# A graph network's third stage: groups are weighed seven steps after their scoring instead of eight

### What is the reference?

```python
src, dst = (edge_index[0], edge_index[1])
x_src = x[src]
q = x[dst] @ Wq_w + Wq_bias
rel_emb = W_r.mean(axis=-1)[edge_type]
key_base = x_src @ Wk1 + rel_emb @ Wk2 + Wk_bias
key_rule = h_R @ Wk3
score_base = jnp.einsum('eo,eo->e', q, key_base)
score_rule = jnp.einsum('eo,ro->er', q, key_rule)
scores = (score_base[:, None] + score_rule) * scale
attn = jax.vmap(lambda s: _seg_softmax(s, dst, num_nodes), in_axes=1, out_axes=1)(scores)
mean_attn = attn.mean(axis=1)
for r in range(num_rel):
    msg = jnp.where((edge_type == r)[:, None], x_src @ W_r[r], msg)
out = jax.ops.segment_sum(msg * mean_attn[:, None], dst, num_segments=num_nodes)
```

### What does the change do?

In round d the distance between scoring a group and weighing it is seven in place of eight. Weighing, summing and flushing of every group of d move one step forward, and the first group of a chunk is weighed in the step in which its chunk's weights come out. The round has one step less.

```diff
-    dict(name="d", heads=4, row=128, msg=64, cols=64, dst=68, rels=REL, scale=0.125, eps=None, lag=8),
+    dict(name="d", heads=4, row=128, msg=64, cols=64, dst=68, rels=REL, scale=0.125, eps=None, lag=7),
```

### What did one profiled run look like?

One profiled execution on the slowest core, in us unless ns is written; L12 is line 12 of the kernel. 1 busy time (PEld: TensorE's weight loads), 2 busy tenths in 40 slices (PEclk: granted clock), 3 DMA queues, 4 the chain that ended last, 5 costly groups with the idle time before them and its releaser, 6 DMA issues. The chain is left out here.

```text
span 14168.1 us, 152285 instructions
## 1 busy us (share of the span) xinstructions
PE 7365.4 (52%) x38527; PEld 6600.5 (47%) x38527; DVE 6498.9 (46%) x11788; ACT 3575.0 (25%) x4864; POOL 7919.4 (56%) x8083
## 2 busy tenths in 40 slices
PE   0466666646665654455555455444455445454552
PEld 0455555545555554444555434444444334444442
DVE  3255555545555555233333434444444634444454
ACT  0122222212222221222222212222222123222220
POOL 3566666626666662666666335555555166666641
PEclk9566666656666665555555555555555556666565
DMA  2333334334333342222222233333333344333330
GB/s 75 76 90 89 90 88 91 88 55 92 90 89 89 89 90 41 52 51 50 51 52 51 42 123 82 79 82 80 81 82 81 91 110 94 93 93 92 93 75 19
DMA packets 1771915, 1105.74 MB, mean 78 GB/s; under 512 B 1407550, under 2 KB 1452626, under 8 KB 1770610
## 3 DMA queue, kind: packets, MB, share of 16 engines
q1 hardware_dynamic: 1513522, 713.54, 20.2%
q0 software_dynamic: 257568, 382.66, 14.3%
HBM read 1000.14 MB, written 94.92 MB: 77 GB/s over the span
## 5 line engine op out<-in xcount | busy, mean ns | idle before, releaser
L994 POOL DMA_INDIRECT ds_gat<-table_d,idxR x1568 | 1502.8, 958 | 1396.6 <-DVE ds_wtd L1149 774.3
L994 POOL DMA_INDIRECT es_gat<-table_e,idxR x1568 | 1535.8, 979 | 936.7 <-issue 557.2
L994 POOL DMA_INDIRECT as_gat<-table_a,idxR x1568 | 1562.9, 997 | 866.6 <-issue 528.5
L994 POOL DMA_INDIRECT cs_gat<-table_c,idxR x1568 | 1542.1, 984 | 891.6 <-issue 516.8
L994 POOL DMA_INDIRECT bs_gat<-table_b,idxR x1568 | 1558.4, 994 | 848.7 <-issue 507.9
L1259 PE MATMUL bs_psA<-bs_ahot,bs_wtd 128*65 128x128 f32 x3136 | 651.0, 358 | 438.0 <-issue 407.1
L1259 PE MATMUL as_psA<-as_ahot,as_wtd 128*65 128x128 f32 x3136 | 650.4, 357 | 437.2 <-issue 401.5
L1259 PE MATMUL es_psA<-es_ahot,es_wtd 128*68 128x128 f32 x3136 | 612.8, 372 | 416.3 <-ACT es_psA L1019 213.3
L1259 PEld LDWEIGHTS as_psA<-as_ahot,as_wtd 128*65 128x65 f32 x3136 | 511.2, 187 | 551.3 <-issue 550.7
L1259 PEld LDWEIGHTS bs_psA<-bs_ahot,bs_wtd 128*65 128x65 f32 x3136 | 512.2, 188 | 547.8 <-issue 546.2
L1259 PE MATMUL cs_psA<-cs_ahot,cs_wtd 128*68 128x128 f32 x3136 | 655.8, 393 | 206.2 <-ACT cs_psA L1019 107.1
(11 more groups left out here) (732 smaller groups left out, 16554.5 us busy)
## 6 DMA issues: line engine op xcount, KB each, us to landing
ds_dst<-dst_d SPq DMA_DIRECT2D x1568, 34.0 KB
as_rank<-rel_d SPq DMA_DIRECT2D x196, 256.0 KB
as_dst<-dst_a SPq DMA_DIRECT2D x1568, 32.0 KB
as_ea<-in_eaT SPq DMA_DIRECT2D x196, 256.0 KB
bs_rank<-rel_d SPq DMA_DIRECT2D x196, 256.0 KB
bs_dst<-dst_b SPq DMA_DIRECT2D x1568, 32.0 KB
bs_ea<-in_eaT SPq DMA_DIRECT2D x196, 256.0 KB
cs_rank<-rel_d SPq DMA_DIRECT2D x196, 256.0 KB
```

Source lines behind the costliest of these rows:

```text
L994: g_.indirect_dma_start(gat[s][:, j, :], None, table, bass.IndirectOffsetOnAxis(ap=m["idxR"][:, g * GROUP + j:g * GROUP + j + 1].bitcast(U ...
```

### How fast was the old version?

| | before |
|---|---|
| time, median of three | 14176.85 us (14149.47 to 14187.72) |
| profiled execution | 14170.23 us, span 14168.1 us |
| POOL busy | 7919.4 us (56%) |
| PE busy | 7365.4 us (52%) |
| DVE busy | 6498.9 us (46%) |
| ACT busy | 3575.0 us (25%) |

### What happened to the run time?

About level: a run takes 0.24% more time than it did.

| | before | after |
|---|---|---|
| time, median | 14174.89 us (15 runs) | 14204.63 us (15 runs) |
| ratio | | 1.0024, interval 1.0016 to 1.0032 |
| span of the profiled execution | 14168.1 us | 14203.7 us |
| first to last scoring of round d (L1189) | 8347.6 to 11100.8 us, 2753.2 us | 8345.5 to 11136.4 us, 2790.9 us |

The change made the kernel slower, by 29.7 us in the median. In the two profiled executions round d is 37.7 us longer, and the spans differ by 35.6 us: all of it lies in d.

A forecast was written before the change was run, and what follows sets the result against it. No busy engine holds round d; POOL's gathers are its densest stream, with half their idle time waiting for the weighing. Recovering 245 us less 54 us gives about 190 us, from 14,177 to 13,990 us; range 13,760 to 14,240 us.

The forecast's parts named there:

- the ring: POOL's gathers in round d: a slot comes free only once its group is weighed; 774.3 of 1396.6 us idle.
- The cost of the wait: First group of each chunk in d: DVE would wait 1.1 us for alpha, 54 us if all on the path.
- the gain: Round d: gathers released one step sooner recover 5 of 15.8 us of weighing wait per chunk, 245 us.
- DVE's 12.9 us stall: Before L1123 in every chunk of d; POOL runs dry behind it, and one more released group fills most of it.
- e's pace: Round e, same number of gathers, distance six: 50.5 us per chunk against 59.2 in d; matching it gives back 427 us.
- The stall that the forecast could not name: DVE's 12.9 us before L1123 in d: no cause in the rows, and it may come back elsewhere.
- The other side: Round d paced by DVE's own chain, gathers early enough, lead worth nothing: 54 us lost, 14,230 us; slower by over 0.3%: 0.25.
- the four steps of lead: Round d, in the case for a slower kernel: a group is scored four steps after its gather is released.

### Why was the prediction wrong?

**The forecast** was 13,990 us, faster by 190 us, with slower at one chance in four. Measured were 14204.63 us against 14174.89 us, slower by 29.7 us (ratio 1.0024, interval 1.0016 to 1.0032). It lies inside the range that was given, 13,760 to 14,240 us, and on the other side of the old time.

**Main cause of the outcome: DVE now waits for the weights in the step that makes them.** DVE ends `Al`, PE and ACT turn it into alpha, and DVE stands idle for 0.97 us before the weighing, 49 times, 47.6 us in all; before the change this idle was 0.4 us. In the middle of the round the stretch between two scorings that holds this wait is 1.02 us longer per chunk, while the three others together are 0.49 us shorter. Three comparisons bind the 30 us to it. With half of the gathers of this round left out, which takes away the long stalls, distance seven still costs 51.3 us against distance eight (13149.74 to 13098.40 us; in the profiled executions round d is 33.0 us longer), and the stretch with the wait is 1.00 us longer. When DVE builds the one-hot rows while alpha is on its way, its wait falls to 10 us, and distance seven (14151.05 us) stands 4.7 us from distance eight in the same order (14146.34 us). And it isn't the ring: with the distance of seven but the old lead the kernel took 14201.37 us.

**The cost of the wait was sized nearly right.** The forecast had 1.1 us per chunk, 54 us in all, if each landed on the path. The trace has 0.97 us and 47.6 us. Of these 29.7 us came through to the time. In the profiled executions 0.52 us per chunk come back between the scorings around r = 0. In the middle of the round (42 chunks) the new wait is 40.2 us and DVE's idle time before its three stalled instructions is 23.7 us less, so they take part of it up. Which of them does the waits don't show, since the idle time moved among them: over the whole round before L1085 from 212.4 to 141.2 us, before L1058 from 368.6 to 416.5 us, before L1123 from 564.8 to 591.1 us, counting for each line what the profile puts down to its main releaser. The long stalls aren't needed for it: with half of the gathers left out 0.32 us per chunk came back too. Whether more of the wait is taken up where the stalls are long rests on single profiled executions and isn't shown.

**The step that failed was the gain: 5 us per chunk, 245 us in all, for releasing each gather one group sooner.** The forecast read POOL's 774 us of waiting for the weighing as time that the ring costs, and took POOL to run dry behind DVE's 12.9 us stall, in a gap that one more released group would fill. The trace of the kernel before has it the other way round: POOL issues gathers through the stall, until 2.96 us before its end in the chunk shown, and is idle only afterwards. Nothing downstream was short of gathered rows: before the change DVE waited once for a gather to land, 6.3 us in the whole round, and POOL had issued the last gather of a group 51.3 us before the group's scoring on average, never less than 43.5 us (groups 24 to 188). POOL's wait was slack that mirrored DVE's pace, and it stayed (794 us after). The direct test has no cost of alpha in it: with the distance of eight and the lead cut to three groups the kernel took 14179.02 us, ratio 1.0006 with an interval of 0.9997 to 1.0015. A group of lead is worth nothing that shows above the noise between three and five, where the forecast had 245 us.

**The comparison with round e was no evidence.** Round e runs 50.5 us per chunk at distance six against 59.2 in d, and the forecast called that "e's pace". Since more lead and a shorter distance did not make d faster, the difference has another source; the runs here don't say which.

**The stall that the forecast could not name is most of what paces d, and it comes from the gathers.** In nearly every chunk DVE stands idle some 13 us before L1123, and for shorter stretches before two other instructions. All idle time before the three is 1372.3 us in the round before the change and 1365.2 us after it. L1123 needs two transposes of PE, recorded as over 13.8 us before it starts in the chunk shown; it starts 3 us after the last of 16 gathers that POOL issued back to back. With half of the gathers left out the idle time before the three fell to 295.4 us, and the round from 2790.9 to 1714.8 us. So the gathers do pace round d, but by how much gathering there is and not by when it is released: the forecast looked for a late gather where the trains of gathers held up the rest. That an earlier release did not help is measured (at distance seven 14204.63 us with the fifth group of lead, 14201.37 us without it).

**The other side was named.** The way to a slower kernel in the forecast (the gathers arrive early enough, lead is worth nothing, only the alpha wait remains, 14,230 us) is what happened; its time was 25 us too high. It deserved the larger chance: the forecast itself had the four steps of lead, 59 us by its own figure for a chunk, against the 8 us for which a group's eight gathers keep POOL busy, and a stall of DVE that no late gather explained.

### What carries over to other kernels?

An engine that fills a ring and waits for a free slot isn't short of slots unless its consumer also waits for the data: look for idle time of the consumer that the landing of that data ends, and price more lead at nothing where there is none. Use a producer's result in the step that makes it only if some work of the consumer that doesn't need it stands in between; here one-hot building of 1.22 us took the wait from 47.6 to 10.3 us per round. And when a wait has no visible cause, change the amount of the suspect's work before you move its time.

### What did the runs show of the hardware that was not expected?

- While POOL issues indirect gathers back to back (one every 1.25 us: 0.94 us and 0.30 us between), what PE has finished reaches the other engines late. At a stall before L1123 PE's last transpose is recorded as over at 9657.97 us, DVE goes on at 9671.77 us, and the last gather ends at 9668.80 us; 46 such waits sum to 591.1 us. Half as many gathers took nearly all of it away (one wait, 6.7 us) and 1055 us off the kernel. In this stall three signals of PE, whose matmuls are recorded as over at 9657.97, 9660.29 and 9661.67 us, are recorded as raised at 9671.75, 9671.84 and 9671.94 us: by these records it is the signals that are late, and they come together. What holds them was not tried, and stays open; the ends of matmuls in the profile are modelled. The page "SBUF — State Buffer" of the Trainium skill, in its section on the two separate sides of SBUF, has only the port pair that DVE and GpSimd share as a place where engines hold each other up. DVE executed nothing in these 13 us, and its next instruction needed PE's transposes, so that pair alone does not account for the stall.
- Two independent instructions of DVE in the other order, once per chunk, are worth 29 us of 14175 at distance eight (14146.34 us, ratio 0.9982, interval 0.9973 to 0.9991), with no wait for alpha to be covered there. Why was not settled.
- A wait of 0.97 us that was added once per chunk on DVE made the chunk longer by 0.52 us in the middle of the round, and by 0.70 us with half of the gathers left out (one profiled execution each).
